# Where the shared expert's output bias is added: as matmuls on PE, or as additions on POOL

### What does this kernel compute?

```python
# attention layer with residual and layer norm (B=8, T=512, D=256), then:
shared = new_gelu(xf @ Wfc_s + bfc_s) @ Wproj_s + bproj_s       # HIDDEN = 1024
...
for e in range(N_EXPERTS):                                      # 8 experts, top 2 of them by gate
    h = new_gelu(xf @ Wfc[e] + bfc[e]) @ Wproj[e] + bproj[e]
    routed = routed + h * gate[:, e:e + 1]
return shared + routed
...
x = _layernorm(x + ffn(x))
```

### Which lines change?

The bias of the shared expert leaves the projection: no matmul with `ones2`, and the first product of each group opens it. The bias row is loaded broadcast to 128 partitions, behind the last use of that buffer by a routed block (`gb_rd`). POOL adds it to the loaded `residual_sums` of each batch, in order of batches, and DVE waits for POOL (`tot_b`) where it waited for the load (`ld_y`). The tiles `bpj` and `bpj_raw`, their memsets on POOL and their splits on DVE go.

```diff
@@ attention, DVE
-            dve.wait_ge(zeroed, 4)
+            dve.wait_ge(zeroed, 2)
...
-            bias_rows(bpj[SHW][0:BR, :], bpj_raw[SHW][:, :])
@@ attention, PE
-                    pe.wait_ge(tab_rd, 5)
...
-                    if j == 0:
-                        mm(out, ones2[:, :], bpj[SHW][:, :], start=t % 2 == 0, stop=False, skip_group_check=True)
@@ experts, SP
             sp.dma_start(bfc[w][:, :], a["bfc"][NE]).then_inc(ld_b[w], 16)
-            sp.dma_start(bpj_raw[w][:, :], a["bproj"][NE]).then_inc(ld_b[w], 16)
+            sp.wait_ge(gb_rd, tiles(ROUTED, False))
+            sp.dma_start(bias_b[w][:, :], a["bproj"][NE, 0:1, :].to_broadcast([P, D])).then_inc(ld_b[w], 16)
@@ experts, POOL
+            w = side(ROUTED)
+            pool.wait_ge(ld_b[w], uses(ROUTED, w) + 32)
+            for b in range(B):
+                pool.wait_ge(ld_y[b], 16)
+                by_token = total_of[b].rearrange("p (t d) -> p t d", t=TT)
+                nc.gpsimd.tensor_tensor(by_token, by_token, bias_b[w][:, :].rearrange("p (o d) -> p o d", o=1).to_broadcast([P, TT, D]),
+                                        ALU.add).then_inc(tot_b, 1)
@@ experts, DVE
-                if not late(r + FIRST):
-                    return
-                dve.wait_ge(ld_b[i], uses(r, i) + 32)
-                link(nc.vector.tensor_copy(bpj[i][0:BR, :], bpj_raw[i][:, :]))
-                tt(bpj[i][LO:BR, :], bpj_raw[i][LO:BR, :], bpj[i][LO:BR, :].bitcast(F32), ALU.subtract).then_inc(bpj_rd, 1)
...
                 dve.wait_ge(pj_mm, (n + 1) * KH)
-                dve.wait_ge(ld_y[n - ROUTED], 16)
+                dve.wait_ge(tot_b, n - ROUTED + 1)
...
                     if piece == "sum":
-                        dve.wait_ge(ld_y[b], 16)
+                        dve.wait_ge(tot_b, b + 1)
@@ experts, PE
-                        if late(n):
-                            pe.wait_ge(bpj_rd, 1)
...
-                    if j == 0 and r is None:
-                        mm(o, ones2[:, :], bpj[w][:, :], start=t % 2 == 0, stop=False, skip_group_check=True)
...
-                        last = mm(o, hs[p][:, cols], wpj[w][ws][:, j, :], start=r is not None and j == 0 and p == 0 and t % 2 == 0,
+                        last = mm(o, hs[p][:, cols], wpj[w][ws][:, j, :], start=j == 0 and p == 0 and t % 2 == 0,
```

More of the change, by code:

```diff
@@ L172, in build @@
         bfc = [keep(f"bfc{i}", [P, KH], F32) for i in range(2)]
-        bpj_raw = [keep(f"bpj_raw{i}", [BR, D], F32) for i in range(2)]
-        bpj = [keep(f"bpj{i}", [P, D], F32R) for i in range(2)]
+        bo_raw = keep("bo_raw", [BR, D], F32)
         xTh, xTl = [keep(f"xT{p}", [P, KD, T], F32R) for p in "hl"]
@@ L187, in attention @@
     ident, ones2, logits = (shared[k] for k in ("ident", "ones2", "logits"))
-    wstage, wfc1, wpj1, bpj_raw, bpj = (shared[k] for k in ("wstage", "wfc1", "wpj1", "bpj_raw", "bpj"))
+    wstage, wfc1, wpj1 = (shared[k] for k in ("wstage", "wfc1", "wpj1"))
     xTh, xTl, uh, ld_xT = (shared[k] for k in ("xTh", "xTl", "uh", "ld_xT"))
@@ L242, in attention @@
         e_hh, e_hl = ([w[i][:, k, :] for i in range(2) for k in range(KD)] for w in (wg, wv))
-        raw_bv, raw_bo = raw[0:BR, 3584:3584 + E], shared["bpj_raw"][1 - SHW]
+        raw_bv, raw_bo = raw[0:BR, 3584:3584 + E], shared["bo_raw"]
         ld_v0, ld_c0, ld_c1, ld_c = sem("norm_consts_loaded"), sem("bias_rows_loaded"), sem("rope_loaded"), sem("consts_loaded")
@@ L268, in attention @@
         res_view = RES[0:N, :].rearrange("(b t p) d -> b p t d", b=B, p=P)
-        CONSTS = 6
+        CONSTS = 5
         def stages(b):
@@ L308, in _ @@
             load(ld_c, (ln2[:, :, :], a["ln2"]), (wr[:, :, :], a["wr"]),
-                 (bfc[SHW][:, :], a["bfc"][NE]), (bpj_raw[SHW][:, :], a["bproj"][NE]))
+                 (bfc[SHW][:, :], a["bfc"][NE]))
             skew = a["ext"][G - 1:G - 1 + (2 * G - 2) * G].rearrange("(j n) -> j n", n=2 * G - 2)[:, 0:G]
@@ L362, in _ @@
         def _(pool):
-            for tile in (bv2, bo2, *bpj):
+            for tile in (bv2, bo2):
                 nc.gpsimd.memset(tile[:, :].bitcast(F32), 0.0).then_inc(zeroed, 1)
@@ L720, in proj @@
                     cols = slice(t * P, (t + 1) * P)
-                    if j == 0:
-                        mm(out, ones2[:, :], bpj[SHW][:, :], start=t % 2 == 0, stop=False, skip_group_check=True)
                     for p, (hs, w) in enumerate(((e_hh, 1), (e_hl, 0), (e_hh, 0))):
-                        last_i = mm(out, hs[j % 4][:, cols], wpj1[w][:, j, :], start=False, stop=j == KH - 1 and p == 2,
+                        last_i = mm(out, hs[j % 4][:, cols], wpj1[w][:, j, :], start=j == 0 and p == 0 and t % 2 == 0, stop=j == KH - 1 and p == 2,
                                     skip_group_check=True)
@@ L852, in step @@
                     if at(2):
-                        pe.wait_ge(tab_rd, 5)
+                        pe.wait_ge(tab_rd, 4)
                     pe.wait_ge(x1l_rd, 2 * c + 2)
@@ L878, in experts @@
     ident, ones2, logits = (shared[k] for k in ("ident", "ones2", "logits"))
-    wstage, wfc1, wpj1, bfc, bpj_raw, bpj = (shared[k] for k in ("wstage", "wfc1", "wpj1", "bfc", "bpj_raw", "bpj"))
+    wstage, wfc1, wpj1, bfc = (shared[k] for k in ("wstage", "wfc1", "wpj1", "bfc"))
     xTh, xTl, uh, ld_xT = (shared[k] for k in ("xTh", "xTl", "uh", "ld_xT"))
@@ L953, in experts @@
         whi_rd = [sem(f"expert_{n}_hi_ready") for n in ("fc", "pj")]
-        w_rd, bpj_rd = [sem(f"expert_{n}_split") for n in ("fc", "pj")], sem("expert_bias_split")
+        w_rd, tot_b = [sem(f"expert_{n}_split") for n in ("fc", "pj")], sem("totals_biased")
         ld_one, ld_one_b, ld_one_x = [sem(f"one_{n}_loaded") for n in ("fc", "pj")], sem("one_biases_loaded"), sem("one_slots_loaded")
```

### What does the profiler show before the change?

How to read it: one execution, slowest core, us unless ns; L and a number is a source line. 1 busy time by engine, 2 the same in 40 slices (tenths; PEclk the granted TensorE clock), 3 DMA queues, 4 the chain that set the end, 5 groups by cost and what they waited for, 6 DMA issues and landing times.

```text
span 952.9 us, 17306 instructions
## 1 busy us (share of the span) xinstructions
PE 899.6 (94%) x5792; PEld 797.3 (84%) x5792; DVE 691.6 (73%) x1727; ACT 549.7 (58%) x1013; POOL 219.4 (23%) x156
## 2 busy tenths in 40 slices
PE   4999998998999989899999999999999999889994
PEld 3778787787788778799999999999999999879994
DVE  5789888889878589666665757576665998815746
ACT  6646655655646635466454555556455888734744
POOL 1000110001000000234353555535343555310000
PEclk9999999999999999999999999999999999989998
DMA  4142223223226422264565748565564877827302
GB/s 162 51 160 67 72 95 110 72 72 110 72 78 214 157 46 89 73 238 114 166 165 130 240 94 237 138 200 136 177 158 119 225 226 218 270 88 226 111 23 89
DMA packets 67255, 130.78 MB, mean 137 GB/s; under 512 B 13980, under 2 KB 52223, under 8 KB 59904
## 3 DMA queue, kind: packets, MB, share of 16 engines
q1 hardware_dynamic: 49872, 107.72, 33.6%
q0 software_dynamic: 13632, 18.69, 11.4%
q10 hardware_dynamic: 3696, 3.67, 1.1%
HBM read 98.18 MB, written 30.83 MB: 135 GB/s over the span
## 4 chain that ended last, share of the span: by engine, by line
PE 50%; DVE 8%; DMA 4%; issue 3%; ACT 1%; POOL 0%; DVEq 0%; SPq 0%; POOLq 0%; ACTq 0%
PE bank L1662 22%; PE bank L1737 21%; DMA k_wstage<-wall 3%; PE bank L1682 3%; PE bank L1688 3%; DVE s_hl L1583 2%; PE bank L1722 1%; DVE s_acc L1439 1%; DMA s_xb<-x_rows,s_token 1%; DVE s_until_map L1441 1%; DVE s_until_map L1440 0%; DVE k_wpj1l L1477 0%; POOL s_xb L1142 0%; DVE s_wfc0l L1477 0%; PE bank L1659 0%
## 5 line engine op out<-in xcount | busy, mean ns | idle before, releaser
L1268 ACT ACTIVATE s_h<-bank,k_bfc 128x512 f32<-128x512 f32 (+1 forms) x216 | 134.4, 622 | 204.9 <-PE bank L1737 183.4
L1583 DVE TENSOR_TENSOR s_hl<-s_h,s_hh 128x512 fp32r<-128x512 f32 (+1 forms) x216 | 131.8, 611 | 145.9 <-ACT s_hh L1272 144.8
L1152 POOL DMA_INDIRECT residual_sums<-s_y,s_dest x64 | 110.5, 1727 | 203.5 <-DVE s_y L1511 190.1
L1272 ACT ACTIVATE s_hh<-s_h 128x512 fp32r<-128x512 f32 (+1 forms) x216 | 122.9, 569 | 9.1
L1737 PE MATMUL bank<-k_uh,k_wfc1h 128*128 128x512 f32 (+1 forms) x384 | 121.8, 366 | 1.1 <-PEq L193 1.0
L1142 POOL DMA_INDIRECT s_xb<-x_rows,s_token x64 | 72.3, 1130 | 210.6 <-DVE s_dest L1453 174.2
L1662 PE MATMUL bank<-s_wpj0l,s_hh 128*128 128x256 f32 x384 | 108.1, 282 | 1.4 <-DVE s_hl L1583 1.4
L1662 PE MATMUL bank<-s_wpj0h,s_hh 128*128 128x256 f32 x384 | 107.9, 281 | 0.0
L1662 PE MATMUL bank<-s_wpj0h,s_hl 128*128 128x256 f32 x384 | 107.7, 280 | 0.0
L1662 PE MATMUL bank<-k_wpj1l,s_hh 128*128 128x256 f32 x352 | 101.2, 288 | 4.1 <-DVE s_hl L1583 4.0
L1662 PE MATMUL bank<-k_wpj1h,s_hl 128*128 128x256 f32 x352 | 99.8, 284 | 0.0
(11 more groups left out here) (338 smaller groups left out, 2204.6 us busy)
## 6 DMA issues: line engine op xcount, KB each, us to landing
k_wstage<-wall SPq DMA_DIRECT2D x42, 1024.0 KB, 6.3
s_acc<-wall SPq DMA_DIRECT2D x14, 1024.0 KB, 8.8
s_x_in<-x SPq DMA_DIRECT2D x8, 512.0 KB, 4.3
s_x_res<-x SPq DMA_DIRECT2D x8, 512.0 KB, 4.5
x_rows<-s_x SPq DMA_DIRECT2D x8, 512.0 KB, 3.5
residual_sums<-s_x SPq DMA_DIRECT2D x8, 512.0 KB, 4.2
x_parts<-s_x1h SPq DMA_DIRECT2D x8, 512.0 KB, 2.6
x_parts<-s_x1l SPq DMA_DIRECT2D x8, 512.0 KB, 3.3
```

What stands on the lines that cost most here:

```text
L1152: pool.indirect_dma_start(RES, bass.IndirectOffsetOnAxis(dest[:, at:at + 1].bitcast(U32), 0), y[:, t, :], None, bounds_check=N + S - 1, co ...
L1268: nc.scalar.activation(h[j % 2][:, cols], b[:, cols], ACT.Gelu_apprx_tanh, bias=bfc[w][:, j:j + 1]).then_inc(h_ev, 1)
L1272: nc.scalar.activation(hh[j % RING][:, cols], h[j % 2][:, cols], ACT.Copy).then_inc(hh_rd, 1)
L1583: tt(hl[j % RING][:, cols], h[j % 2][:, cols], hh[j % RING][:, cols].bitcast(F32), ALU.subtract).then_inc(hl_rd, 1)
```

### What were the times without the change?

| what | value |
|---|---|
| time, median of 3 | 954.27 us |
| profiled execution, its own time | 954.7 us |
| span of its trace | 952.9 us |
| PE busy | 899.6 us (94%) |
| DVE busy | 691.6 us (73%) |
| ACT busy | 549.7 us (58%) |
| POOL busy | 219.4 us (23%) |
| mean granted PE clock | 0.985 |
| bias matmuls of L1659 in the trace | 28, at 330.1 to 922.8 us |
| PE waiting for DVE's `hl` at L1662, 325 to 412 us | 4.0 us in 3 waits, the longest 3.6 us |
| the 7.8 us that PE idles before the first `LATE` block | ends at 837.53 us; the loads of `xTl` for it were issued at 824.94 us and took 12.5 us to land |
| loads of `residual_sums`, issued 863.3 to 868.9 us | 3.8, 6.8, 8.8 us to landing (min, median, max) |

### What was predicted before the run?

PE was taken to bound the kernel where the change acts; -1.4 -0.5 -0.9 +2.0 +0.3 gave about -0.5 us, so 953.8 us, no change that matters. The range was 950.8 to 956.8 us.

### Did it help?

Slower: a run takes 0.74% more time than it did.

The changed kernel took 961.75 us (median of 8 runs, 960.48 to 966.53), the kernel before 954.63 us on the same chip (8 runs, 954.18 to 958.54): a ratio of 1.0074, 95% interval 1.0051 to 1.0096. It is slower by about 7.1 us. The profiled execution took 964.4 us, with a span of 962.6 us, against 952.9 us before.

What follows compares the result with a forecast made beforehand.

Steps and rivals of the forecast that it cites:

- PE bounds the kernel there: Around 875 us, PE's matmuls follow each other without a gap; a bias matmul delays the next by 0.12 us.
- 32 matmuls are worth at most 3.8 us: Shared and last four blocks: removing 32 bias matmuls at 0.12 us each gains at most 3.8 us.
- 1.4 us in the early blocks: Four shared blocks ahead of the routed ones: 1.4 of 1.9 us kept, as PE also waited for DVE there.
- 0.5 + 0.9 us in the late ones: Last four blocks: gains of 0.5 and 0.9 us in the sum, the 0.9 us from the last two blocks.
- an addition takes about 2.5 us: POOL, eight batches: each 128x1024 addition takes about 2.5 us, 20 us in all, one after another.
- the first load lands near 867 us: Loads ahead of POOL's additions: the first lands near 867 us.
- batch 4 is ready near 879.7 us: POOL's fifth addition: result ready near 879.7 us, where DVE wanted it at 875.02 us.
- DVE stalls some 4.7 us for batch 4: DVE, ahead of the split for j=2: executing in order, it stalls some 4.7 us.
- PE loses about 2 us by it: PE, after DVE's stall: late statistics cost about 2 us before DVE's idle time swallows the rest.
- the strongest way to the other side: POOL's additions slow DVE or exceed 2.5 us; at 3.5 us each, 958 us. Chance of slower overall: 0.14.
- the later issue of the token loads costs at most 0.4 us: Before 837.53 us: later token loads cost at most 0.4 us, since PE's idle time ends with loads behind DMA backlog.

Runs made afterwards that it cites:

- the kernel with five additions: Against the kernel whose eight POOL additions go to an unread tile and nobody waits: only batches 0 to 4 added, bias left out; 961.78 us, ratio 1.0072.

### Why was the prediction wrong?

The main cause of the 7.1 us: while POOL adds the bias row to the residual sums, reading and writing SBUF, every large DVE operation with two SBUF inputs is stretched. `hl`, the part of the hidden layer that DVE forms in each of a block's eight steps j and PE reads for the projection, takes 1.5 to 2.8 us in place of 0.69, and the two sums of 128x1024 that DVE makes between j=0 and j=1 take 6.8 us in place of 2.35. With the additions left out the kernel took 954.15 us (0.9982 of before); with the same additions in a tile that nobody reads or waits for, 962.48 us (1.0069), as slow as the changed kernel's 961.75 us (1.0074). The late `hl` of j=1 leaves PE idle for 4.1 us, and behind that its clock is granted at half for 3.4 us. By the stage from the first gelu of the second late block to the end, the additions cost 8.55 us, and the removed matmuls pay back 1.45 of them.

Point by point:

- That PE bounds the kernel there, and that 32 matmuls are worth at most 3.8 us: right where it was read, in the late blocks, where 16 matmuls gave 2.0 us. The prediction counted 1.4 us in the early blocks and 0.5 + 0.9 us in the late ones, and the 0.5 has no working: eight matmuls at 0.12 us are 0.96. In the early blocks, 0.3 us of 1.4 was kept in the three blocks behind the attention phase in the one profile of each kernel, where PE waited for DVE and ACT 7.9 us in place of 6.0. The whole removal, measured alone, gave 1.7 us by the medians; its interval, 0 to 3.4 us, doesn't exclude the 2.8 us counted.
- That an addition takes about 2.5 us, that the first load lands near 867 us and that batch 4 is ready near 879.7 us: the addition took 2.40 us when undisturbed, and the first started at 869.87 us in an execution that was 2.6 us later there. But the median was 2.9 us, as DVE also holds POOL up, and batch 4 was ready at 884.6 us.
- That DVE stalls some 4.7 us for batch 4, which makes the `hl` of j=2 late, and that PE loses about 2 us by it: this is the step that failed. DVE didn't stall for batch 4 at all. It lost 8.3 us in five stretched operations before the `hl` of j=1 was done, and that `hl` stands ahead of batch 4 in DVE's list, so no wait for batch 4 could touch it. PE idled 4.1 us there, and 6.1 us in four waits where the kernel before had none. When DVE came to batch 4, the result had just got there.
- The term that was missing is this stretching. The prediction took the duration of every DVE operation from places where POOL was still, and named a slower DVE only as the strongest way to the other side, at 958 us. The trace of the kernel before could have given its size. The row of 5.04 us from which the additions were priced has this beside it (timelines of DVE and POOL, then the same DVE pair without a neighbour):

```profile
140.09 5.62 DVE L569 TENSOR_TENSOR s_x1l<-s_x1T,s_x1h 128x512 fp32r<-128x512 f32 x2
140.12 5.04 POOL L376 TENSOR_TENSOR k_wfc1l<-k_wstage,k_wfc1h 128x2048 fp32r<-128x2048 f32 x1 [32.04 <-DVE s_u L636]
...
283.45 1.29 DVE L569 TENSOR_TENSOR s_x1l<-s_x1T,s_x1h 128x512 fp32r<-128x512 f32 x2
```

- The pure wait is not free either, but no run measures it at the predicted size. With POOL only filling five tiles of 2.85 us, DVE waited 7.1 us, nothing was stretched, PE idled 4.7 us, and the ratio to the kernel before was 1.0047 against 0.9982 without additions, some 6 us. Undisturbed additions of 2.40 us would make the wait some 4.4 us by estimate, close to the 4.7 that were predicted. Wait and stretching don't add up: DVE's stretched work takes up the time in which it would have waited. So with additions as long as they were here, taking away either of them alone did not bring the time back.
- Not in the sum at all: that idle time of PE is paid a second time. Behind 4.1 us of it the granted clock was 0.50 for 3.4 us, in which PE made 15 matmuls, and some 1.7 us were lost.
- That the later issue of the token loads costs at most 0.4 us: the trace agrees. PE's idle time ahead of them was 7.75 us for 7.77; issued later, they landed sooner after their issue.

What the runs leave open is how the loss splits between executions: the half clock was read in one profile of each kernel, and it was there after idle times of 4.11, 4.08, 4.01 and 2.87 us and not after 2.98 us.

### What carries over to other kernels?

Work on POOL is not free because POOL is idle. Before moving an elementwise operation there, list what DVE runs at the same time and how many of its inputs lie in SBUF; price those with two at two to four times their length, as here, or by the rows in which DVE already runs beside POOL, and follow them to the engine that waits for them. A removed instruction is worth its distance only where the engine doesn't wait anyway: leave the work out altogether in one run first, and see what the removal alone can give. And where several causes delay the same value, take each away alone and both together, for either may be enough.

### What did the runs show of the hardware?

- An addition of POOL with SBUF inputs and a DVE operation with two SBUF inputs take turns. The `hl` that started at 871.28 us, in the middle of POOL's addition of 869.87 to 872.27 us, ended at 872.82 us, 0.55 us behind the addition's end, where it takes 0.69 us alone. The two 128x1024 sums took 3.4 us each in place of 1.2, and the addition that started at 877.90 us, between their starts, took 3.39 us in place of 2.40. The Trainium skill, page "SBUF — State Buffer", section "Who interferes with whom", says that a DVE instruction with two SBUF inputs contends with a GpSimd instruction that reads SBUF, and not with one that only writes it. This case agrees on both counts: beside POOL's fills `hl` took 0.69 us.
- DVE operations with one SBUF input, or with one in PSUM, were untouched by the additions: 0.41 us for adding a PSUM bank of 128x256, and 0.40 us for one of the statistics.
- A fill on POOL held up a DVE operation with one input: an integer shift of 128x8, 0.17 us long otherwise, took 2.62 us and ended with the fill. The same section of that page of the Trainium skill says that `tensor_scalar` can, when its operands meet certain conditions, enter a mode in which it needs the port pair shared with GpSimd, and that the later of the two then blocks fully. The row, a `tensor_scalar`, agrees, and shows that eight columns are enough.
- Behind 4.1 us without matmuls, PE's granted clock was at half for 3.4 us, and at half for most of 7 us in the kernel with five additions. That added 1.7 us to 4.1 us of idle time in the first and about 2.7 us in the second.
